# Node normalisation moved from VectorE to ScalarE, turned queries and casts exchanged between the two, and one statistics pass less in the router of a graph layer

## The chip, the cores and the metric

One NeuronCore of a Trainium2 chip runs the whole layer in one launch. The metric is the device time of the launch in microseconds (us). In the tables PE is TensorE (matrix products and transposes), DVE is VectorE, ACT is ScalarE, POOL is GpSimd, which here issues the indirect transfers, and SP is SyncE, which issues most plain transfers.

## What the kernel computes

A layer over 6250 nodes with 256 features each: a layer norm, a graph attention and a linear attention over the same normalised nodes, both added to the input, and then a mixture of eight experts of which each node uses two. Cut to what matters here:

```python
xn = layernorm(x)
# graph attention: h = xn @ W, one row per node, gathered along 206250 edges
h = (xn @ W).reshape(n, 4, 64); h = where(isnan(h), 0, h)
h_l, h_r = (a_l * h).sum(-1), (a_r * h).sum(-1)
# linear attention
y = xn / max(norm(xn), 1e-12) * g_pre * 16
q, k, v = split(y @ w_qkv, 3)                 # 128 columns each
q = softmax(q over the 32 of a head) * scale;  k = softmax(k over the nodes)
mix = rmsnorm((q @ context(k, v)) @ w_out + b_out, g_out) + xn
x = x + graph_attention + mix
# experts
u = layernorm(x)
weights, idx = top_2(softmax(u @ Wr + br))
v2 = layernorm(u)                             # the experts' own norm, on u
x = x + sum(weights * expert(idx, v2))        # 256 -> 1024 -> gelu -> 256
```

## The kernel before

The nodes lie in 49 tiles of 128 (`NT`), `X` holds them in SBUF. The program has six stages, one after the other. Engines inside a stage run in parallel and wait for one another by semaphores; the order on each engine is the order in which its code is written, and no planner changes it.

1. The edges are sorted on DVE.
2. `nodes` first takes the statistics of all tiles (`bn_stats`, L659). Then comes the **projection loop**, two tiles (`u` = 0 and 1) per turn. For tile t+2 DVE makes the normalised tile `xn` (L696) and adds it to `X` (L698). PE turns `xn` (L814, into `ps_t`), ACT copies it out (L582, `turned_copy`), PE multiplies it by the two weights (L820 into `ps_g`, L822 into `ps_q`; below "products"), ACT copies `ps_g` (L594) and `ps_q` (L595) out, DVE compares (L712) and keeps the heads (L714), forms the two sums per head (L717 to L721) and finishes the row (L722), which ACT stores by a DMA (L575, `store_row`). On PE the order is: transposes of tile t+1, then products of tile t. On ACT: store the row of t-1, turned copy of t+1, the copies of t. All tiles of this loop have two buffers.
3. Still in `nodes`: the softmax over nodes and the context (L771 and around), then the **mix loop**: DVE scales a query tile (L780, `q_tile`), PE turns it (L873), ACT copies it out (L630, `keep_q`), PE multiplies it (L882), ACT squares with a sum (L637) and copies (L638).
4. `attention` starts with a short preparation: `breaks` goes to DRAM (four transfers of SP, to `breaks_kept`), PE turns the start marks into `ps_last` (L969), DVE casts them to `last_of` (four casts, L956). After that comes the edge loop, which gathers rows by indirect DMAs of POOL (L1064), 1808 of them.
5. `experts` starts with the router. It works in five chunks of tiles (`CHUNKS`). For a chunk DVE adds the graph part (L1473, L1474), takes statistics (L1477), normalises (L1486, into `acc`), takes statistics of the result (L1493), and from PE's logits chooses two experts and a place for each node (L1504 to L1549). ACT makes `d_v`, two copies of each tile normalised twice (L1440), and POOL scatters them into the experts' slots, two scatters per tile (L1415, 98 in all).
6. The experts' matrix products.

Of the kernel before, what the change touches and what calls it, by code (L numbers as in the profile page):

```python
# [9 lines left out]
ALU = mybir.AluOpType  # L10
# [49 lines left out]
def first_then_rest(engine, turns, body):  # L60

    body(0)
    with engine.Fori(1, turns) as i:
        body(i)
# [407 lines left out]
def nodes(nc, v):  # L472
# [8 lines left out]
    with ExitStack() as s:  # L481
# [18 lines left out]
        rms = carve(NT)  # L500
        xn = carve(2 * D).rearrange("p (b c) -> p b c", b=2)
# [40 lines left out]
        names = ("weights_loaded", "moments_done", "sigma_ready", "act_chain", "dve_chain", "normed", "transposed", "xnt_ready",  # L542
# [8 lines left out]
        def _(act):  # L551
# [50 lines left out]
            act.wait_ge(S["normed"], 1)  # L602
            turned_copy(0, 0)
            first_then_rest(act, NT // 2, pair)
# [21 lines left out]
            def keep_q(t, u):  # L626
                act.wait_ge(S["q_t"], t + 1)
                if not isinstance(t, int) or t > 1:
                    act.wait_ge(S["mixed"], t - 1)
                act.activation(qt[:, u, :], ps_t[u][:, 0, :], ACT.Copy).then_inc(S["q_t_kept"], 1)  # L630

            def mix_tile(i, u):
                t = i * 2 + u
                if not isinstance(t, int) or t + 1 < NT:
                    keep_q(t + 1, 1 - u)
# [9 lines left out]
            keep_q(0, 0)  # L645
# [9 lines left out]
        def _(dve):  # L655
# [18 lines left out]
            c.link(dve.tensor_tensor(rms, rms, rstd, ALU.mult))  # L674
# [4 lines left out]
            for k in range(KC):  # L679
                c.link(dve.tensor_scalar(w_all[:, k, GW:GW + QW], w_all[:, k, GW:GW + QW], gpre[:, k:k + 1], None, ALU.mult))  # L680
# [10 lines left out]
            def norm(t, u):  # L691
                tt = bass.ds(t, 1)
                if not isinstance(t, int) or t > 1:
                    dve.wait_ge(S["transposed"], t - 1)
                    dve.wait_ge(S["x_plus"], t - 1)
                dve.tensor_scalar(xn[:, u, :], X[:, tt, :].rearrange("p a c -> p (a c)"), mean[:, tt], rstd[:, tt], ALU.subtract, ALU.mult).then_inc(S["normed"], 1)  # L696
                dve.wait_ge(S["normed"], t + 1)
                dve.tensor_tensor(X[:, tt, :].rearrange("p a c -> p (a c)"), X[:, tt, :].rearrange("p a c -> p (a c)"), xn[:, u, :], ALU.add).then_inc(S["x_plus"], 1)  # L698

            def tile(i, u):  # L700
# [3 lines left out]
                if not isinstance(t, int) or t + 2 < NT:  # L704
                    norm(t + 2, u)
# [21 lines left out]

            norm(0, 0)
            norm(1, 1)
            first_then_rest(dve, NT // 2 - 1, pair)  # L730
            pair(NT // 2 - 1)
# [50 lines left out]

            def q_pair(i):
                q_tile(i, 0)
                q_tile(i, 1)

            first_then_rest(dve, NT // 2, q_pair)
            q_tile(NT // 2, 0)

# [18 lines left out]
        def _(pe):  # L808
# [28 lines left out]

            transposes(0, 0)
# [54 lines left out]
def attention(nc, v):  # L893
# [13 lines left out]
    with ExitStack() as s:  # L907
# [4 lines left out]
        with ExitStack() as s2:  # L912
# [7 lines left out]
            ps_last = [pb(s2, f"ps_last{i}", [P, 512]) for i in range(GP)]  # L920
            turned, last_turned, chain, ranks_made, breaks_made, kept = (sem(n) for n in (
# [13 lines left out]
            def _(dve):  # L935
# [14 lines left out]
                for u in range(GP):  # L950
                    now = ps[u][:].bitcast(I32).rearrange("p (k i) -> p k i", k=GT)[:, :, 0:NP]
                    dve.wait_ge(turned, u + 1)
                    c.link(dve.tensor_scalar(columns[:, :, u * GT:(u + 1) * GT].rearrange("p i k -> p k i"), now, (1 << COLBITS) - 1, None, ALU.bitwise_and))
                for u in range(GP):
# [3 lines left out]
                c.done(1)  # L958
# [338 lines left out]
def experts(nc, v):  # L1297
# [11 lines left out]
    CHUNKS = (7, 12, 12, 11, 7)  # L1309
# [6 lines left out]
    with ExitStack() as s:  # L1316
# [8 lines left out]
        with ExitStack() as s2:  # L1325
            moment_names = ("mean1", "rstd1", "var1", "sig1", "mean2", "rstd2", "var2", "sig2", "shift2")
            mean1, rstd1, var1, sig1, mean2, rstd2, var2, sig2, shift2 = (sb(s2, "f_" + n, [P, NT]) for n in moment_names)
# [3 lines left out]
            stats = sb(s2, "f_stats", [P, 2, NT, 6])  # L1331
# [33 lines left out]
                     "ut_kept", "logits_done", "logits_shifted", "prob_made", "shifts_made", "counted", "count_summed", "weights_turned",  # L1365
# [55 lines left out]
            def _(act):  # L1421
# [11 lines left out]
                def normed_twice(c):  # L1433
                    act.wait_ge(S["shifts_made"], c + 1)
                    if uses(c):
                        act.wait_ge(S[f"dispatched{c % 2}"], uses(c))
                    for j in range(CHUNKS[c]):
                        t = FIRST[c] + j
                        for n in range(2):
                            act.activation(v_tile[:, c % 2, j, n, 0:D], acc[:, t, 0:D], ACT.Identity, bias=shift2[:, t:t + 1],  # L1440
                                           scale=rstd2[:, t:t + 1]).then_inc(S["doubled"], 1)

                sigma(0, var1, sig1, 1)
                for c in range(len(CHUNKS)):
                    keep_turned(c)
                    sigma(c, var2, sig2, 2)
                    if c + 1 < len(CHUNKS):
                        sigma(c + 1, var1, sig1, 1)
                    act.wait_ge(S["logits_shifted"], c + 1)
                    act.activation(prob[:, tiles(c), :], prob[:, tiles(c), :], ACT.Exp).then_inc(S["prob_made"], 1)  # L1450
                    normed_twice(c)

            @block.vector
            def _(dve):
# [4 lines left out]
                def moments(c, n, mean, dev, var):  # L1459
                    st = stats[:, n - 1, tiles(c), :]  # L1460
                    mean, dev, var = mean[:, tiles(c)], dev[:, tiles(c)], var[:, tiles(c)]
# [6 lines left out]
                    dve.tensor_scalar(var, var, LN_EPS, None, ALU.add).then_inc(S[f"f_moments{n}"], 1)  # L1468

                def finished(c):  # L1470
# [5 lines left out]
                    for t in range(FIRST[c], FIRST[c + 1]):  # L1476
                        last = tick(dve.bn_stats(stats[:, 0, t, :], X[:, t, :]))  # L1477
                    need(last)
                    moments(c, 1, mean1, rstd1, var1)

                def normed(c):
# [3 lines left out]
                    def u(t):  # L1485
# [14 lines left out]
                def shifted(c):  # L1500
# [7 lines left out]
                    link(dve.reciprocal(rstd2[:, tiles(c)], sig2[:, tiles(c)]))  # L1508
                    dve.scalar_tensor_tensor(shift2[:, tiles(c)], mean2[:, tiles(c)], -1.0, rstd2[:, tiles(c)], ALU.mult, ALU.mult).then_inc(S["shifts_made"], 1)
# [400 lines left out]
```

## Time and profile before

| | us |
|---|---|
| three timed runs | 4295.23, 4297.71, 4297.90 |
| median | 4297.71 |
| the profiled execution's own time | 4298.61 |
| its span, first to last instruction | 4296.8 |

| engine | busy us | share of the span |
|---|---|---|
| DVE | 3152.7 | 73% |
| PE | 2600.1 | 61% |
| POOL | 2043.4 | 48% |
| ACT | 1971.6 | 46% |

No engine is busy throughout, since the stages have different limits. A share over the whole span therefore says little about one stage; the rows below are taken from the stages that the change touches, and each reads as: start or line, duration, engine, line of the code, operation, what is written and read, and in brackets how long the engine had been idle and what ended that. The mean granted TensorE clock over the span is 0.804 of full speed, where 0.5 is 1.2 GHz and 1.0 is 2.4 GHz.

### The profile page before, as it was taken

What the parts mean: (1) busy time and instruction counts of PE and PEld (TensorE: products, weight loads), DVE (VectorE), ACT (ScalarE), POOL (GpSimd) and SP (SyncE); (2) the same over time, 40 slices, a digit from 0 to 9 for tenths busy, and PEclk for the clock granted to TensorE, in tenths of its full rate; (3) what the DMA queues carried; (4) which work ended last, traced back from release to release, by engine and by line L of the source; (5) the groups of instructions that cost most, each with busy time, mean ns of one, the idle gap of its engine ahead of it and who ended that gap; (6) DMA issues with size and microseconds to landing.
All of it is one profiled execution on the core that took longest, in us unless ns stands there. A gap on an engine that the chain in (4) does not pass through costs nothing. (4 is left out here: it accounts for less than half of the span.)

```text
span 4296.8 us, 68904 instructions
## 1 busy us (share of the span) xinstructions
PE 2600.1 (61%) x15059; PEld 2063.2 (48%) x15059; DVE 3152.7 (73%) x8116; ACT 1971.6 (46%) x6009; POOL 2043.4 (48%) x2038
## 2 busy tenths in 40 slices
PE   0011147463666666666666666666666428999996
PEld 0011124242544444444444545444555428999996
DVE  7998987826667666767666667666666847888885
ACT  3000012251555454555555555555555446777774
POOL 0000000004777777777777777777776361222221
PEclk9975568775788888888787788788877558999998
DMA  2000000003444444444444444444443237777775
GB/s 75 0 0 0 0 28 27 17 0 124 132 132 132 136 132 132 133 135 133 132 136 132 131 131 136 133 131 132 136 132 113 83 133 204 218 209 208 218 209 162
DMA packets 257696, 503.72 MB, mean 117 GB/s; under 512 B 57260, under 2 KB 163574, under 8 KB 256704
## 3 DMA queue, kind: packets, MB, share of 16 engines
q0 software_dynamic: 107616, 268.44, 23.4%
q1 hardware_dynamic: 140896, 222.28, 16.4%
q10 hardware_dynamic: 8960, 11.04, 0.8%
q14 instruction: 209, 1.71, 0.1%
q8 instruction: 15, 0.25, 0.0%
HBM read 452.74 MB, written 54.33 MB: 118 GB/s over the span
## 5 line engine op out<-in xcount | busy, mean ns | idle before, releaser
L1064 POOL DMA_INDIRECT rows<-table,indices x1808 | 1752.7, 969 | 1559.3 <-DMA indices<-columns 1008.6
L1291 PE MATMUL ps_sum<-rows,keys 128*128 128x265 f32 x3616 | 1218.8, 493 | 355.6 <-ACT rows L1096 332.1
L1291 PEld LDWEIGHTS ps_sum<-rows,keys 128*128 128x128 f32 x3616 | 837.7, 244 | 588.6 <-ACT rows L1096 269.4
L1096 ACT ACTIVATE rows<-rows 128x64 f32<-128x64 f32 x3616 | 907.5, 336 | 0.0
L1194 DVE SCALAR_TENSOR_TENSOR acc<-acc,scale,part 128x65 f32 x1808 | 401.2, 283 | 73.2 <-DVE part L1187 17.6
L1267 PE MATMUL ps_turned<-identb,in_row_t 128*128 128x128 bf16 x1808 | 207.1, 246 | 407.6 <-ACT keys L1090 328.9
L1716 POOL DMA_INDIRECT sums<-acc,token_i x112 | 179.4, 1601 | 552.0 <-DVE acc L1791 525.2
L1267 PEld LDWEIGHTS ps_turned<-identb,in_row_t 128*128 128x128 bf16 x1808 | 137.9, 111 | 545.7 <-ACT keys L1090 393.9
L1864 PE MATMUL ps_y<-w_parts,hid 128*128 128x256 f32 x2688 | 337.4, 285 | 10.8 <-DVE hid L1825 7.8
L1852 PE MATMUL ps_h<-xt,w_parts 128*128 128x256 f32 x2688 | 334.4, 284 | 13.0 <-DVE xt L1813 13.0
L1077 ACT ACTIVATE hr_kept<-rows 128x64 f32<-128x64 f32 x113 | 36.4, 322 | 659.2 <-DMA rows<-table,indices 659.2
L1864 PEld LDWEIGHTS ps_y<-w_parts,hid 128*128 128x128 f32 x2688 | 325.6, 192 | 23.9 <-DVE hid L1825 23.0
L1852 PEld LDWEIGHTS ps_h<-xt,w_parts 128*128 128x128 f32 x2688 | 329.1, 193 | 13.3 <-issue 13.3
L1205 DVE TENSOR_TENSOR rows<-rows,ps_sum 128x512 f32<-128x512 f32 x452 | 308.8, 683 | 4.1 <-issue 0.2
L1090 ACT ACTIVATE keys<-ps_turned 128x512 f32<-128x512 bf16 x452 | 263.2, 582 | 68.5 <-PE ps_turned L1267 65.9
L1753 ACT ACTIVATE acc<-ps_h,b1t 128x256 f32<-128x256 f32 x448 | 212.0, 474 | 179.0 <-PE ps_h L1852 170.1
L1133 DVE TENSOR_TENSOR_SCAN ps_hr<-lane_breaks,ps_hr 16x512 f32<-16x512 f32 x113 | 137.2, 1214 | 178.8 <-PE ps_hr L1253 177.9
L1085 ACT ACTIVATE rows<-below 128x64 f32<-128x64 f32 x113 | 36.2, 320 | 432.6 <-DVE below L1155 432.6
L1127 DVE COPY left<-left_parts 128x12 bf16 x452 | 92.3, 204 | 185.3 <-issue 185.2
L1187 DVE TENSOR_TENSOR part<-ps_sum,scale 128x260 f32<-128x260 f32 x452 | 192.4, 426 | 41.6 <-issue 16.9
L1769 DVE TENSOR_TENSOR w_parts<-acc,w_parts 128x1024 fp32r<-128x1024 f32 x112 | 132.3, 1222 | 73.9 <-ACT w_parts L1728 73.9
L279 ACT ACTIVATE acc<-ps_across 128x512 f32<-128x512 f32 x14 | 8.4, 597 | 375.2 <-PE ps_across L459 375.2
(347 smaller groups left out, 4054.0 us busy)
## 6 DMA issues: line engine op xcount, KB each, us to landing
acc<-in_L_ffn_W_dram SPq DMA_DIRECT2D x112, 1024.0 KB, 5.5
ranks<-ranks_kept SPq DMA_DIRECT2D x113, 512.0 KB
rows<-table,indices POOLq DMA_INDIRECT x1808
acc<-in_slots SPq DMA_DIRECT2D x56, 258.0 KB
table<-acc ACTq DMA_DIRECT2D x49, 130.0 KB, 1.9
X<-in_x_dram SPq DMA_DIRECT2D x6, 1024.0 KB
breaks_kept<-breaks SPq DMA_DIRECT2D x4, 1024.0 KB, 7.0
lane_breaks<-breaks_kept SPq DMA_DIRECT2D x113, 32.0 KB
```

What stands on the lines that cost most here:

```text
L1064: pool.indirect_dma_start(rows[:, u, t, 0:TW], None, table, bass.IndirectOffsetOnAxis(indices[:, u, t:t + 1], 0)).then_inc(S[f"gathered{u} ...
L1090: act.activation(in_row[:, g * GT:(g + 1) * GT, :].rearrange("p k r -> p (k r)"), ps_turned[:], ACT.Copy).then_inc(S["in_row_kept"], 1)
L1096: act.activation(heads[:, t, h, 0:HD], heads[:, t, h, 0:HD], ACT.Copy, scale=heads[:, t, h, HD:HP]).then_inc(S["last_messages_made"], 1)
L1187: dve.tensor_tensor(part[:, g % 2], ps_sum[:, g, 0:TW].rearrange("p (h c) -> p h c", h=HEADS), scale[:, 1, :, g:g + 1].broadcast_to([P, HE ...
L1194: dve.scalar_tensor_tensor(a, a, scale[:, 0, h, g:g + 1], part[:, g % 2, h, :], ALU.mult, ALU.add).then_inc(S["acc_added"], 1)
L1205: dve.tensor_tensor(heads[:, t:t + VT, :, 0:HD], heads[:, t:t + VT, :, 0:HD], weights[:, g].unsqueeze(3).broadcast_to([P, VT, HEADS, HD]), ...
L1267: ins = pe.transpose(ps_turned[:, k * P:(k + 1) * P], in_row_t[:, u, t * P:(t + 1) * P], identb[:])
L1291: ins = pe.matmul(ps_sum[:, g, 0:TW + HEADS + 1], in_row[:, g * GT + k, :], rows[:, u, g * GT + k, 0:TW + HEADS + 1], start=(k == 0), stop ...
L1716: pool.indirect_dma_start(sums, bass.IndirectOffsetOnAxis(token_i[:, u, j:j + 1], 0), slot_out[:, u, j, :], None, compute_op=ALU.add).then ...
L1753: act.activation(hid_full[:, f, :], ps_h[f % HB][:, 0:SG], ACT.Gelu, bias=b1t[:, bass.ds(e * FC + f, 1)]).then_inc(S["gelu_done"], 1)
L1852: ins = pe.matmul(ps_h[f % HB][:, 0:SG], w1_parts[:, u, a, k, f * P:(f + 1) * P], xt[:, u, b, k, :], start=(n == 0 and k == 0), stop=(n == ...
L1864: ins = pe.matmul(ps_y[u][:, j, :], hid[:, a, f, j * P:(j + 1) * P], w2_parts[:, u, b, f, :], start=(f == 0 and n == 0), stop=(f == FC - 1 ...
```

## The change

Four parts, in three stages.

**A, projection loop.** `norm` moves from DVE to ACT. `xn` becomes one ACTIVATE with a scale and a bias per partition, `xn = rstd*X + shift`, and `X` another, `X = gain*X + shift`, where `gain = rstd + 1` and `shift = -mean*rstd` come from two small DVE operations ahead of the loop. On ACT `norm(t+2)` stands behind the two copies of tile t. PE waits once, ahead of its first transposes, for the loaded and the scaled weights.

```diff
-            act.wait_ge(S["normed"], 1)
+            act.wait_ge(S["norm_shifts"], 1)
+            norm(0, 0)
+            norm(1, 1)
             turned_copy(0, 0)
...
+            def norm(t, u):
+                tt = bass.ds(t, 1)
+                xt = X[:, tt, :].rearrange("p a c -> p (a c)")
+                if not isinstance(t, int) or t > 1:
+                    act.wait_ge(S["transposed"], t - 1)
+                act.activation(xn[:, u, :], xt, ACT.Identity, bias=shift[:, tt], scale=rstd[:, tt]).then_inc(S["normed"], 1)
+                act.wait_ge(S["normed"], t + 1)
+                act.activation(xt, xt, ACT.Identity, bias=shift[:, tt], scale=gain[:, tt]).then_inc(S["x_plus"], 1)
...
                 act.activation(h_raw[:, u, :], ps_g[u][:, 0:GW], ACT.Copy).then_inc(S["h_copied"], 1)
                 act.activation(qkv[:, bass.ds(t, 1), 0:QW].rearrange("p a c -> p (a c)"), ps_q[u][:, 0:QW], ACT.Copy,
                                scale=rms[:, bass.ds(t, 1)]).then_inc(S["qkv_kept"], 1)
+                if not isinstance(t, int) or t + 2 < NT:
+                    norm(t + 2, u)
...
-                dve.tensor_scalar(xn[:, u, :], X[:, tt, :].rearrange("p a c -> p (a c)"), mean[:, tt], rstd[:, tt], ALU.subtract, ALU.mult).then_inc(S["normed"], 1)
-                dve.wait_ge(S["normed"], t + 1)
-                dve.tensor_tensor(X[:, tt, :].rearrange("p a c -> p (a c)"), X[:, tt, :].rearrange("p a c -> p (a c)"), xn[:, u, :], ALU.add).then_inc(S["x_plus"], 1)
...
+            c.tick(dve.tensor_scalar(gain, rstd, 1.0, None, ALU.add))
+            c.publish(dve.scalar_tensor_tensor(shift, mean, -1.0, rstd, ALU.mult, ALU.mult), S["norm_shifts"], 1)
...
+            pe.wait_ge(S["weights_loaded"], 160)
+            pe.wait_ge(S["weights_scaled"], KC)
             transposes(0, 0)
```

ACT's turn of the projection loop, one tile of the two, before:

```order
L575 ISA
L575 DMA table<-acc 128x260
L579 REGISTER_ALU
L582 ACTIVATE acc<-ps_t 128x256
L594 ACTIVATE acc<-ps_g 128x256
L595 ISA
L595 ACTIVATE qkv<-ps_q,acc 128x384
```

and after the change, where L577 is the DMA, L593 the turned copy, L605 and L606 the two copies, L585 `xn` and L587 `X`:

```order
L577 ISA
L577 DMA table<-acc 128x260
L593 ACTIVATE acc<-ps_t 128x256
L605 ACTIVATE acc<-ps_g 128x256
L606 ISA
L606 ACTIVATE qkv<-ps_q,acc 128x384
L585 ISA x2
L585 ACTIVATE acc<-X,acc 128x256
L586 REGISTER_ALU
L587 ISA
L587 ACTIVATE X<-X,acc 128x256
```

The two normalising instructions of tile t+2 now stand behind the copies of tile t, and those read what the products of tile t wrote; PE's own order is as before.

**B, mix loop.** `keep_q`, the copy of the turned queries out of PSUM, moves from ACT to DVE, where it alternates with `q_tile`, one tile behind it.

```diff
+            def keep_q(t, u):
+                dve.wait_ge(S["q_t"], t + 1)
+                if not isinstance(t, int) or t > 1:
+                    dve.wait_ge(S["mixed"], t - 1)
+                dve.tensor_copy(qt[:, u, :], ps_t[u][:, 0, :]).then_inc(S["q_t_kept"], 1)
+
             def q_pair(i):
-                q_tile(i, 0)
                 q_tile(i, 1)
+                keep_q(i * 2, 0)
+                q_tile(i + 1, 0)
+                keep_q(i * 2 + 1, 1)
```

DVE's turn of the mix loop before, where both rows of work are `q_tile`:

```order
L780 ISA
L780 REGISTER_ALU
L780 TENSOR_TENSOR acc<-qkv,acc 128x128
L780 ISA x2
L780 TENSOR_TENSOR acc<-qkv,acc 128x128
L63 REGISTER_ALU
L63 COMPARE_AND_BRANCH
```

and after, with `q_tile` at L775 and `keep_q` at L782:

```order
L775 ISA x2
L775 TENSOR_TENSOR acc<-qkv,acc 128x128
L781 REGISTER_ALU
L782 COPY acc<-ps_t 128x128
L773 ISA
L775 ISA
L775 REGISTER_ALU
L775 TENSOR_TENSOR acc<-qkv,acc 128x128
L779 REGISTER_ALU
L782 COPY acc<-ps_t 128x128
L63 REGISTER_ALU
L63 COMPARE_AND_BRANCH
```

DVE has four operations a turn in place of two; ACT keeps the square and the copy.

**C, attention's preparation.** The four casts of `ps_last` to `last_of` move from DVE to ACT.

```diff
-                for u in range(GP):
-                    dve.wait_ge(last_turned, u + 1)
-                    c.link(dve.tensor_copy(last_of[:, :, u * GT:(u + 1) * GT].rearrange("p i k -> p k i"),
-                                           ps_last[u][:].rearrange("p (k i) -> p k i", k=GT)[:, :, 0:NP]))
...
+            @block.scalar
+            def _(act):
+                for u in range(GP):
+                    act.wait_ge(last_turned, u + 1)
+                    act.activation(last_of[:, :, u * GT:(u + 1) * GT].rearrange("p i k -> p k i"),
+                                   ps_last[u][:].rearrange("p (k i) -> p k i", k=GT)[:, :, 0:NP], ACT.Copy).then_inc(last_kept, 1)
```

**D, router.** The second statistics are no longer taken from the normalised tiles. Their variance is the first variance (without the epsilon) times `rstd1` twice, their mean is taken as zero, so that `d_v` is a copy with a scale and no bias. The chunks are smaller at the start and larger at the end. On ACT the second square root comes ahead of the turned copies.

```diff
-    CHUNKS = (7, 12, 12, 11, 7)
+    CHUNKS = (6, 10, 12, 12, 9)
...
-                            act.activation(v_tile[:, c % 2, j, n, 0:D], acc[:, t, 0:D], ACT.Identity, bias=shift2[:, t:t + 1],
-                                           scale=rstd2[:, t:t + 1]).then_inc(S["doubled"], 1)
+                            act.activation(v_tile[:, c % 2, j, n, 0:D], acc[:, t, 0:D], ACT.Copy, scale=rstd2[:, t:t + 1]).then_inc(S["doubled"], 1)
...
+                    sigma(c, var2, sig2, 2)
                     keep_turned(c)
-                    sigma(c, var2, sig2, 2)
...
-                    u(FIRST[c])
-                    for t in range(FIRST[c], FIRST[c + 1]):
-                        if t + 1 < FIRST[c + 1]:
-                            u(t + 1)
-                        dve.wait_ge(S["u_made"], t + 1)
-                        last = tick(dve.bn_stats(stats[:, 1, t, :], acc[:, t, 0:D]))
-                    need(last)
-                    moments(c, 2, mean2, rstd2, var2)
+                    spread = var2[:, tiles(c)]
+                    link(dve.tensor_tensor(spread, spread, rstd1[:, tiles(c)], ALU.mult))
+                    link(dve.tensor_tensor(spread, spread, rstd1[:, tiles(c)], ALU.mult))
+                    dve.tensor_scalar(spread, spread, LN_EPS, None, ALU.add).then_inc(S["f_moments2"], 1)
```

DVE's first chunk, after the graph part has been added and its statistics taken, begins after the change so (L1493 is the reciprocal, L1500 the normalisation of a tile, L1483 the next chunk's first addition):

```order
L1493 RECIPROCAL f_rstd<-f_sig 128x6
L1496 TENSOR_TENSOR f_var<-f_var,f_rstd 128x6
L1497 TENSOR_TENSOR f_var<-f_var,f_rstd 128x6
L1498 TENSOR_SCALAR f_var<-f_var 128x6
L1500 TENSOR_SCALAR acc<-X,f_mean,f_rstd 128x256 x6
L1483 TENSOR_TENSOR acc<-acc,den 128x40x64
```

Before, seven normalisations alternated there with seven passes of statistics (L1493 of the kernel before) and were followed by seven small operations.

## Rows read from the trace of the kernel before

**Rows 1.** Busy us by stretch (window: length, busy of engines, granted clock, DMA).

```profile
576.00:812.00 236.00, 167.07 (x490) 96.44 (x490) 182.87 (x491) 55.65 (x147) 0.00 (x0) 0.83 0.08 27
592.00:596.00 4.00, 3.75 (x9) 1.70 (x8) 3.25 (x10) 0.61 (x3) 0.00 (x0) 0.61 0.06 21
```

**Rows 2.** Groups of the projection loop: busy us, mean ns, idle before and its releasers.

```profile
L696 DVE TENSOR_SCALAR acc<-X,acc 128x256 f32 (+1 forms) x49 | 20.3, 415 | 25.4 <-DVE acc L722 25.4
L582 ACT ACTIVATE acc<-ps_t 128x256 f32<-128x256 f32 x49 | 18.9, 387 | 176.0 <-DVE acc L722 110.6 <-PE ps_q L822 59.8 <-DVE acc L696 5.3
```

**Rows 3.** Timeline of DVE in the projection loop: start us, duration us.

```profile
586.95 0.42 DVE L712 TENSOR_TENSOR acc<-acc,ps_g 128x256 f32<-128x256 f32 x1
...
787.86 0.42 DVE L712 TENSOR_TENSOR acc<-acc,ps_g 128x256 f32<-128x256 f32 x1
...
790.72 0.17 DVE L722 TENSOR_SCALAR acc<-acc 128x4 f32 x1
...
792.93 0.42 DVE L712 TENSOR_TENSOR acc<-acc,ps_g 128x256 f32<-128x256 f32 x1
...
804.70 0.17 DVE L722 TENSOR_SCALAR acc<-acc 128x4 f32<-128x4 f32 x1
...
806.30 0.42 DVE L712 TENSOR_TENSOR acc<-acc,ps_g 128x256 f32<-128x256 f32 x1 [1.04 <-ACT acc L594]
```

**Rows 4.** Timeline of ACT: copies of one tile, and normalisations with two pointers in the router.

```profile
595.39 0.39 ACT L582 ACTIVATE acc<-ps_t 128x256 f32<-128x256 f32 x1 [3.64 <-PE ps_q L822]
...
595.93 0.59 ACT L595 ACTIVATE qkv<-ps_q,acc 128x384 f32 x1
...
3413.36 11.88 ACT L1440 ACTIVATE d_v<-acc,f_shift,f_rstd 128x256 f32<-128x256 f32 x24
```

**Rows 5.** Timeline of PE in the projection loop.

```profile
586.20 0.44 PE L814 MATMUL ps_t<-ident,acc 128*128 128x128 f32 x2 [1.58 <-DVE acc L696]
...
590.95 0.44 PE L814 MATMUL ps_t<-ident,acc 128*128 128x128 f32 x2 [1.91 <-DVE acc L696]
...
592.47 2.76 PE L822 MATMUL ps_q<-acc 128*128 128x384 f32 x4
...
763.49 0.44 PE L814 MATMUL ps_t<-ident,acc 128*128 128x128 f32 x2 [0.61 <-DVE acc L696]
...
764.63 1.45 PE L822 MATMUL ps_q<-acc 128*128 128x384 f32 x4
...
792.22 0.44 PE L814 MATMUL ps_t<-ident,acc 128*128 128x128 f32 x2 [2.30 <-DVE acc L696]
...
793.62 2.77 PE L822 MATMUL ps_q<-acc 128*128 128x384 f32 x4
```

**Rows 6.** Timelines of PE and DVE in the mix loop.

```profile
905.48 0.33 PE L873 MATMUL ps_t<-ident,acc 128*128 128x128 f32 x1
...
907.58 0.32 PE L873 MATMUL ps_t<-ident,acc 128*128 128x128 f32 x1
...
906.07 0.29 DVE L780 TENSOR_TENSOR acc<-qkv,acc 128x128 f32 x1 [1.10 <-PE ps_t L873]
```

**Rows 7.** Casts on DVE, and SP's waits from 985 to 1020 (total, times, longest).

```profile
1000.55 8.28 DVE L956 CAST last_of<-ps_last 128x452 bf16<-128x452 f32 x4
...
SPq L912 <- DMA breaks_kept<-breaks: 8.3, 1, 8.3
...
SPq L912 <- PEq L912: 2.0, 1, 2.0
```

**Rows 8.** Timelines of POOL and DVE in the router.

```profile
3400.54 3.35 POOL L1415 DMA_INDIRECT in_slots<-d_v,d_slot  x1 [0.30 <-issue]
...
3421.20 0.97 POOL L1415 DMA_INDIRECT in_slots<-d_v,d_slot  x1 [7.54 <-ACT d_v L1440]
...
3365.01 0.20 DVE L1483 RECIPROCAL f_rstd<-f_sig 128x7 f32<-128x7 f32 x1 [0.28 <-ACT f_sig L1424]
...
3370.86 3.35 DVE L1473 TENSOR_TENSOR acc<-acc,den 128x3072 f32<-128x3072 f32 x1
```

More of the change, by code:

```diff
@@ L500, in nodes @@
         rms = carve(NT)
+        shift = carve(NT)
+        gain = carve(NT)
         xn = carve(2 * D).rearrange("p (b c) -> p b c", b=2)
@@ L600, in pair @@
                 tile(i, 1)
-            act.wait_ge(S["normed"], 1)
+            act.wait_ge(S["norm_shifts"], 1)
+            norm(0, 0)
+            norm(1, 1)
             turned_copy(0, 0)
-            first_then_rest(act, NT // 2, pair)
+            first_then_rest(act, NT // 2 - 1, pair)
+            pair(NT // 2 - 1)
             tile(NT // 2, 0)
@@ L624, in _ @@
             ktile_exp(NT // 2, 0)
[L626 to L630, printed above, removed]
             def mix_tile(i, u):
                 t = i * 2 + u
-                if not isinstance(t, int) or t + 1 < NT:
-                    keep_q(t + 1, 1 - u)
                 act.wait_ge(S["mixed"], t + 1)
@@ L726, in pair @@
                 tile(i, 1)
[L728 to L731, printed above, removed]
+            first_then_rest(dve, NT // 2, pair)
             tile(NT // 2, 0)
@@ L781, in q_tile @@
                                   qkv[:, bass.ds(t, 1), 0:HID].rearrange("p a (h d) -> p (a h) d", h=MH), sums, ALU.mult).then_inc(S["q_scaled"], 1)
+            def keep_q(t, u):
[3 more added lines that the diff above has]
+                dve.tensor_copy(qt[:, u, :], ps_t[u][:, 0, :]).then_inc(S["q_t_kept"], 1)
             def q_pair(i):
-                q_tile(i, 0)
                 q_tile(i, 1)
+                keep_q(i * 2, 0)
+                q_tile(i + 1, 0)
+                keep_q(i * 2 + 1, 1)
+            q_tile(0, 0)
             first_then_rest(dve, NT // 2, q_pair)
-            q_tile(NT // 2, 0)
+            keep_q(NT - 1, 0)
             dve.wait_ge(S["mix_sigma"], 1)
@@ L1325, in experts @@
         with ExitStack() as s2:
-            moment_names = ("mean1", "rstd1", "var1", "sig1", "mean2", "rstd2", "var2", "sig2", "shift2")
-            mean1, rstd1, var1, sig1, mean2, rstd2, var2, sig2, shift2 = (sb(s2, "f_" + n, [P, NT]) for n in moment_names)
+            moment_names = ("mean1", "rstd1", "var1", "sig1", "rstd2", "var2", "sig2")
+            mean1, rstd1, var1, sig1, rstd2, var2, sig2 = (sb(s2, "f_" + n, [P, NT]) for n in moment_names)
             den = sb(s2, "den", [P, NT, HEADS])
@@ L1457, in _, with moments @@
                 link, tick, need = c1.link, c1.tick, c1.need
-                def moments(c, n, mean, dev, var):
-                    st = stats[:, n - 1, tiles(c), :]
-                    mean, dev, var = mean[:, tiles(c)], dev[:, tiles(c)], var[:, tiles(c)]
+                def moments(c):
+                    st = stats[:, tiles(c), :]
+                    mean, dev, var = mean1[:, tiles(c)], rstd1[:, tiles(c)], var2[:, tiles(c)]
                     tick(dve.tensor_tensor(mean, st[:, :, 1], st[:, :, 4], ALU.add))
@@ L1467, in moments @@
                     link(dve.scalar_tensor_tensor(var, var, 1.0 / D, dev, ALU.mult, ALU.add))
-                    dve.tensor_scalar(var, var, LN_EPS, None, ALU.add).then_inc(S[f"f_moments{n}"], 1)
+                    dve.tensor_scalar(var1[:, tiles(c)], var, LN_EPS, None, ALU.add).then_inc(S["f_moments1"], 1)
                 def finished(c):
@@ L1476, in finished @@
                     for t in range(FIRST[c], FIRST[c + 1]):
-                        last = tick(dve.bn_stats(stats[:, 0, t, :], X[:, t, :]))
+                        last = tick(dve.bn_stats(stats[:, t, :], X[:, t, :]))
                     need(last)
-                    moments(c, 1, mean1, rstd1, var1)
+                    moments(c)
                 def normed(c):
@@ L1483, in normed @@
                     link(dve.reciprocal(rstd1[:, tiles(c)], sig1[:, tiles(c)]))
[L1485 to L1495 removed]
+                    spread = var2[:, tiles(c)]
+                    link(dve.tensor_tensor(spread, spread, rstd1[:, tiles(c)], ALU.mult))
+                    link(dve.tensor_tensor(spread, spread, rstd1[:, tiles(c)], ALU.mult))
+                    dve.tensor_scalar(spread, spread, LN_EPS, None, ALU.add).then_inc(S["f_moments2"], 1)
+                    for t in range(FIRST[c], FIRST[c + 1]):
+                        dve.tensor_scalar(acc[:, t, 0:D], X[:, t, :], mean1[:, t:t + 1], rstd1[:, t:t + 1], ALU.subtract, ALU.mult).then_inc(S["u_made"], 1)
                 def each(a, c):
@@ L1507, in shifted @@
                     dve.wait_ge(S["f_sigma2"], c + 1)
-                    link(dve.reciprocal(rstd2[:, tiles(c)], sig2[:, tiles(c)]))
-                    dve.scalar_tensor_tensor(shift2[:, tiles(c)], mean2[:, tiles(c)], -1.0, rstd2[:, tiles(c)], ALU.mult, ALU.mult).then_inc(S["shifts_made"], 1)
+                    dve.reciprocal(rstd2[:, tiles(c)], sig2[:, tiles(c)]).then_inc(S["scales_made"], 1)
                 def choose(c, values, n):
```

24 lines of the change are left out of this document (9 added, 15 removed).

## The prediction

> **What bounds the kernel now.** I read the busy times by stretch first, then the groups of the projection loop, then the timelines of one tile on DVE, ACT and PE. The gathers of the edge loop and the experts' products keep their instructions, so only four places can move the time.
>
> In the projection loop (576 to 812) DVE is busy 182.87 of 236 us and PE 167.07, at a mean granted clock of 0.83 [rows 1]; ACT is idle in front of its turned copy for 176.0 us, of which 110.6 end with DVE's last row operation and 59.8 with PE [rows 2]. So two chains take turns. One is DVE and ACT: row finished (the end of L722), store, turned copy, copy of `ps_g`, comparison L712, and DVE's work up to the next finished row. The other is PE whenever its clock is at the lower level, 1.2 GHz: of the stretch 592 to 596 it is busy 3.75 of 4 us at a granted clock of 0.61 [rows 1].
>
> From one L712 to the next the loop takes 4.784 us: 586.95 to 787.86 are 42 tiles [rows 3]. A tile of PE, from the start of its transposes to the end of its products, takes 2.59 us at 2.4 GHz (763.49 to 766.08). Of the 46 that start from 586.20 to 801.24, 25 are like it, 2.59 to 2.85. The other 21 take 3.74 to 4.47, since the clock stood at the lower level for a part of them; their mean is 4.19, the first is that of 590.95 with 4.28, the last that of 792.22 with 4.17 [rows 5]. Today such a slow tile mostly fits into the pause behind it, because PE's next transposes wait for DVE's L696 and not for PE's own products [rows 5].
>
> **The change part by part. A, normalisation on ACT.** Without L696 and L698 DVE's turn from L712 to a finished row stays: 787.86 to 790.89, 3.03 us. From the finished row to the next L712 the tail of the loop, where nothing is normalised any more, shows what ACT's path alone takes: 804.87 to 806.30, 1.43, against 2.04 at 790.89 to 792.93 [rows 3]. So the chain of DVE and ACT comes down to 4.46 a tile, a gain of 0.32, and 45 tiles of that are -14.6. ACT has the room: its 55.65 us over 49 tiles are 1.14 a tile [rows 1], and two more of 0.59 make 2.3.
>
> But `xn` of tile t+2 now stands on ACT behind the two copies of tile t, and these wait for the products of t. PE has the transposes of t+2 in front of the products of t+1. That closes a ring that is not there today: products end; ACT's first copy starts 0.16 later (ACT starts at 595.39 where L822 ended at 595.23); 0.27 to the second copy (half of the 0.54 from 595.39 to 595.93); 0.49 to the next start (its 0.58 less an overlap of 0.1, as 24 of L1440 in 11.88 show a step of 0.49); 0.59 for `xn`, from L1440's form with two pointers; and some 0.07 to PE, about half of the 0.16 [rows 4, 5]. Sum 1.58, the pause that PE cannot avoid. With a fast tile the ring is 1.58 + 2.59 = 4.17, under 4.46 and so hidden. With a slow tile it is 1.58 + 4.19 = 5.77, nothing hides it, and the 21 slow tiles each lose 1 us against 4.784.
>
> What the loop costs thus hangs on the clock. If the clock falls in as many tiles as today, a tile takes (25 x 4.46 + 21 x 5.77)/46 = 5.06, and 45 of them are +12.4. If it never falls, -14.6. Before slow tiles the trace shows pauses of PE of 1.91 (ahead of 590.95) and more; the tile after the pause of 1.58 at 586.20 ran fast [rows 5]. After the change a fast tile leaves a pause of 4.46 - 2.59 = 1.87, in every tile, which is next to the 1.91. I therefore take the mixed clock and +12.4; the bounds are -14.6 and, with all tiles slow, 45 x (5.77 - 4.784) = +44.
>
> The Trainium skill bears on this in "TensorE: Matmul & The Clock Gate", section "HAM oscillation": bursts of matmuls with waits between them make the clock drop and the slow start is paid for again and again, and the advice is to arrange the loop so that PE does not wait. The trace agrees that it swings (0.61 beside a mean of 0.83, [rows 1]). By the rule the change, which ties every burst to ACT's work on the one before, keeps the swings; without it the loop would give the -14.6.
>
> "ScalarE: Activation LUTs", "Rules for kernel authors", also speaks against A: multiplications and additions belong on VectorE. The trace agrees in size, 415 ns for L696 against 0.59 for ACT's form; the 0.17 lies on the ring and would be 21 x 0.17 = 3.6 us of the price, if ACT's form were as quick as DVE's.
>
> The start of the loop: PE waits for DVE's scaled weights and ACT's first `xn` in place of DVE's first, behind fewer small operations of DVE (0.17 us each by the smallest, L722 [rows 3]; about eight less, two or three more): -1, between 0 and -2.
>
> **B, turned queries on DVE.** One turn (two tiles) of the mix loop takes 2.10, 905.48 to 907.58 on PE, and DVE waits 1.10 in it for PE [rows 6]. After, DVE has four operations of 0.29 (I take L780's, the nearest of that size), and a loop turn that costs it 0.61 where it stands on the path (2.04 less 1.43, [rows 3]): 1.77. ACT loses two copies and has less than that. With 0.03 for handing over, 1.80; 20 to 21 turns run at the higher clock, -6. Bounds: to 1.6, about -10; and if each of the four also waits 0.26 for PE, 1.16 + 4 x 0.26 + 0.61 = 2.81, about +15.
>
> **C, casts on ACT.** L956 holds DVE for 8.28 from 1000.55, to 1008.83. But SP in the same place waits 8.3 us for the transfer of `breaks_kept`, and behind that only 2.0 for the engines [rows 7]. With the casts gone from DVE the transfer ends last: -2.0. Bounds: 0, if ACT's four casts are half again as long and start late, and -2.
>
> **D, router.** The path to the first scatter is DVE's. L1483 to the next chunk's L1473 is 3365.01 to 3370.86, 5.85 for seven tiles with their second statistics [rows 8]. After: four small operations of 0.2 and six normalisations at some 0.35, 2.9, so -2.95. The next chunk's two additions, 3.35 each for twelve tiles [rows 8], are for ten: -1.1, and two statistics less, -0.7. One tile less in chunk 0 saves a seventh of its two additions of 2.0 and its statistics, -0.9. Sum -5.7. POOL then stands idle for 7.54 once, before chunk 1 [rows 8]; chunk 1's own preparation shrinks by about 5 us and it starts some 10 earlier, against 5.7 and two scatters less in front (12 for 14, 1.27 each), so that the idle time falls by about 2.5. Against that, scatters that lie beside DVE's additions are stretched, 3.35 in place of 0.97 [rows 8]; chunks 2 to 4 hold 33 tiles in place of 30 and their additions stretch by some 1.5 more. Sum -6.7, from -3 (the idle time stays, and 3 us are given back to the collisions) to -8.5. Moving the square root ahead on ACT and the copy with one pointer for two cost nothing: POOL needs 2.54 a tile for two scatters, ACT 1.2.
>
> Sum on the profiled execution's 4298.61: -1 + 12.4 - 6 - 2.0 - 6.7 = -3.3, 4295.3. It lies 0.9 above the median of the timed runs, 4297.71, so I forecast 4294.
>
> **The rivals.** First, the clock stays at 2.4 GHz through the projection loop. For it: a tile in step has equal pauses of 1.87, none of them as long as the 2.30 ahead of the slow tile at 792.22 [rows 5]. Against it: 1.91 preceded slow tiles. It gives -1 - 14.6 - 6 - 2 - 6.7 = -30.3, 4268 and 4267 by the median. Second, and slower than before: the ring holds PE at the lower clock in most tiles. With every tile slow the sum is -1 + 44 - 14.7 = +28, 4326. It decides from the point where A's loop costs what the rest saves and 0.2% beyond: about 25 us, 5.34 a tile, two thirds of the tiles slow. Against it, a slow tile's own pause is 1.58, the same as that of 586.20, behind which a fast tile came [rows 5]. Third, B's handovers take effect one after the other: +15 in place of -6, 4315; against it, `q_tile` of the next tile stands between and covers PE's turn. That D's chunks collide more is within D's bounds.
>
> **How the numbers follow.** Mixed clock 0.50, with its own range of 4284 to 4305; full clock 0.30; mostly slow 0.13; the mix loop slower 0.07. About 0.2% (8.6 us) is what a measurement here tells from no change, so 4289 and 4306 are the limits. Faster: 0.29 of the second case and 0.09 of the first, 0.38. Slower: 0.12, 0.04 and 0.02, 0.18. The rest, 0.44, is no change. The range 4264 to 4310 leaves out about 0.15 above, the most of the last two cases, and 0.05 below.
>
> **What would show it.** In the projection loop of the changed kernel: L712's successor at 5.06 us a tile on average, 4.46 in fast stretches and about 5.8 in slow ones, PE's transposes released by ACT's `xn`, and a pause of 1.58 behind slow products. A steady 4.46 with the clock at 1.00 would make the forecast wrong towards 4267. In the mix loop, turns of 1.80. At 1007, SP released by the transfer with no wait behind it. In the router, a first scatter 5.7 earlier than 37.7 us after the stage's begin and one idle stretch of about 5 us. I would be wrong in another way if ACT's two new operations took much longer than 0.59, or if DVE's own operations slowed down beside them.

## The result and the profile after

The changed kernel takes 4264.01 us (median of four runs, 4259.75 to 4265.07) against 4297.81 for the kernel before on the same chip: 0.9921 of it, with an interval of 0.9903 to 0.9938. That is 33.8 us faster. The forecast was 4294, no change; the time lies at the lower end of the range, 4264 to 4310, and close to the first rival, 4267. Its profiled execution took 4264.50, span 4262.5, mean granted clock 0.826 (0.804 before).

Where the time came from, by the starts of the same operations in both traces (us):

| stretch, from and to | before | after | gain |
|---|---|---|---|
| start of the first statistics | 554.18 | 554.57 | -0.4 |
| from there to tile 1's comparison | 32.77 | 31.25 | 1.5 |
| 45 tiles of the projection loop (4.778 and 4.387 each) | 215.00 | 197.42 | 17.6 |
| from tile 46 to the softmax | 11.56 | 11.16 | 0.4 |
| softmax and context, to the first scaled queries | 81.95 | 81.92 | 0.0 |
| mix loop, to the norm's first operation | 55.41 | 46.22 | 9.2 |
| the addition to `X`, to the first operation of `attention` | 37.00 | 36.94 | 0.1 |
| preparation of `attention`, to the first gather | 25.01 | 22.40 | 2.6 |
| edge loop, to the router's first operation | 2341.07 | 2345.02 | -3.9 |
| router, to the end of the last scatter | 179.96 | 173.50 | 6.5 |
| experts | 762.89 | 762.10 | 0.8 |

The stretches of parts A to D thus give 19.5, 9.2, 2.6 and 6.5 us, and the edge loop, whose instructions are the same, takes 3.9 back.

The projection loop after, as busy times by stretch (length; PE, PEld, DVE, ACT, POOL; granted clock; DMA), answers to [rows 1]:

```profile
576.00:640.00 64.00, 39.90 (x145) 24.48 (x144) 40.39 (x116) 31.53 (x72) 0.00 (x0) 0.96 0.08 27
640.00:700.00 60.00, 36.73 (x139) 22.46 (x138) 39.53 (x110) 29.74 (x69) 0.00 (x0) 1.00 0.09 30
700.00:780.00 80.00, 47.80 (x180) 29.28 (x180) 53.19 (x146) 40.87 (x93) 0.00 (x0) 1.00 0.09 31
```

From 584 to the end of the loop at 784, the clock stands at the upper level throughout. There is no slow tile after the first. PE's timeline in the middle of the loop answers to [rows 5]:

```profile
766.90 0.44 PE L818 MATMUL ps_t<-ident,acc 128*128 128x128 f32 x2 [1.69 <-ACT acc L585]
767.18 1.03 PE L824 MATMUL ps_g<-acc 128*128 128x256 f32 x4
768.04 1.45 PE L826 MATMUL ps_q<-acc 128*128 128x384 f32 x4
771.23 0.44 PE L818 MATMUL ps_t<-ident,acc 128*128 128x128 f32 x2 [1.74 <-ACT acc L585]
771.52 1.13 PE L824 MATMUL ps_g<-acc 128*128 128x256 f32 x4
772.49 1.45 PE L826 MATMUL ps_q<-acc 128*128 128x384 f32 x4
```

PE is released by ACT's `xn` (L585), as forecast, but its pauses (its idle time ahead of the next transposes, in brackets) are 1.69 to 1.75 from 600 on, not 1.87, and alike from tile to tile. Two small differences make up the 0.13. PE's work on a tile is 2.59 in one buffer and 2.71 in the other (766.90 to 769.49, 771.23 to 773.94), where 2.59 was taken for both. And the chain of ACT and DVE is shorter than 4.46, as ACT and DVE show:

```profile
597.93 0.34 ACTq L577 DMA_DIRECT2D table<-acc  x1
598.45 0.38 ACT L593 ACTIVATE acc<-ps_t 128x256 f32<-128x256 f32 x1 [2.08 <-PE ps_q L826]
602.34 0.34 ACTq L577 DMA_DIRECT2D table<-acc  x1
602.79 0.38 ACT L593 ACTIVATE acc<-ps_t 128x256 f32<-128x256 f32 x1 [1.98 <-PE ps_q L826]
599.14 0.42 DVE L710 TENSOR_TENSOR acc<-acc,ps_g 128x256 f32<-128x256 f32 x1 [0.50 <-ACT acc L605]
602.00 0.17 DVE L720 TENSOR_SCALAR acc<-acc 128x4 f32 x1
603.48 0.42 DVE L710 TENSOR_TENSOR acc<-acc,ps_g 128x256 f32<-128x256 f32 x1 [0.91 <-ACT acc L605]
```

From the issue of the store to the turned copy it is 0.52 in one tile of a turn and 0.45 in the other. From the finished row (602.17) to the next comparison (603.48) it is 1.31, where the tail of the kernel before had shown 1.43 [rows 3]. That comparison comes 4.34 after the one at 599.14; in the other tile of the turn it is 4.44.

In the mix loop a turn takes 1.70 (PE's transposes, which answer to [rows 6]), and DVE's loop turn costs 0.31:

```profile
883.11 0.32 PE L879 MATMUL ps_t<-ident,acc 128*128 128x128 f32 x1
884.81 0.32 PE L879 MATMUL ps_t<-ident,acc 128*128 128x128 f32 x1
885.37 0.69 PE L888 MATMUL ps_g<-acc 128*128 128x256 f32 x2 [0.24 <-ACT qkv L646]
884.07 0.29 DVE L775 TENSOR_TENSOR acc<-qkv,acc 128x128 f32 x1 [0.31 <-issue]
```

In the preparation of `attention`, SP's waits answer to [rows 7]: the transfer is as long as before and the wait for the engines behind it is 0.2 in place of 2.0.

```profile
SPq L918 <- DMA breaks_kept<-breaks: 8.3, 1, 8.3
SPq L918 <- PEq L918: 0.2, 1, 0.2
```

In the router, POOL's first scatter, a stretched one and the first scatter of chunk 1 answer to [rows 8]:

```profile
3358.55 1.02 POOL L1426 DMA_INDIRECT in_slots<-d_v,d_slot  x1 [29.68 <-DVE d_v L1553]
...
3362.44 3.27 POOL L1426 DMA_INDIRECT in_slots<-d_v,d_slot  x1 [0.30 <-issue]
...
3382.68 1.06 POOL L1426 DMA_INDIRECT in_slots<-d_v,d_slot  x1 [4.66 <-ACT d_v L1451]
```

The idle time ahead of chunk 1 is 4.66 in place of 7.54, as forecast ("about 5").

### The profile page after: what moved, and what is told of

Its sections match the earlier page's. It is cut to its first block and busy times, and to the rows that moved or that the text cites. A ratio compares the mean times of both kernels' runs of the same rounds, so it can differ in the third digit from the quotient of the medians.

```text
span 4262.5 us, 68833 instructions
## 1 busy us (share of the span) xinstructions
PE 2526.9 (59%) x15059; PEld 2031.0 (48%) x15059; DVE 3097.6 (73%) x7991; ACT 2013.2 (47%) x6062; POOL 2050.7 (48%) x2038
## 5 line engine op out<-in xcount | busy, mean ns | idle before, releaser
L1302 PE MATMUL ps_sum<-rows,keys 128*128 128x265 f32 x3616 | 1194.0, 485 | 418.4 <-ACT rows L1107 358.7
L1302 PEld LDWEIGHTS ps_sum<-rows,keys 128*128 128x128 f32 x3616 | 824.4, 240 | 644.8 <-ACT rows L1107 272.6
L1278 PE MATMUL ps_turned<-identb,in_row_t 128*128 128x128 bf16 x1808 | 192.6, 234 | 382.4 <-ACT keys L1101 346.0
```

Of the source, the lines that this page charges most:

```text
L1278: ins = pe.transpose(ps_turned[:, k * P:(k + 1) * P], in_row_t[:, u, t * P:(t + 1) * P], identb[:])
L1302: ins = pe.matmul(ps_sum[:, g, 0:TW + HEADS + 1], in_row[:, g * GT + k, :], rows[:, u, g * GT + k, 0:TW + HEADS + 1], start=(k == 0), stop ...
```

## The experiments

The question was why the clock did not fall, and whether the ring that the forecast rests on is there at all.

**More work for VectorE.** Three kernels lengthen DVE's turn of a projection tile by products that repeat part of its work and change no value; `c.turn` counts the chained operations of a turn and goes up with them. The smallest:

```diff
-                c.turn(t, 5)
+                c.turn(t, 6)
...
+                c.link(dve.tensor_tensor(prod[:, 0:HD], row_tile[:, u, 0, 0:HD], a_both[:, 0:HD], ALU.mult))
                 for n in range(2):
```

> The changed kernel with one small product more (64 columns, about 0.2 us with its wait) in VectorE's turn of each projection tile. A tile of the changed kernel takes 4.39 us on average, TensorE pauses 1.7 in it and the granted clock stands at 1.00 from 584 to 792. Theory 1 (the ring from the products over ScalarE's normalisation back to the transposes exists, but shows only when the clock falls, and the clock falls when the pauses become as long as in the kernel before, 1.91 and more): the pause becomes about 1.9, the border; either 4.6 us a tile at 1.00, or some slow tiles near 5.8 and a mean clock under 0.95. Theory 2 (the clock stays because the pauses are now even, whatever their length): 4.6 us a tile, clock 1.00.

The other two, with `for n in (0, 0, 1):` and `for n in (0, 0, 1, 1):` in place of `for n in range(2):`

> The changed kernel with one of VectorE's two products of a projection tile computed twice, about 0.45 us more in its turn. Theory 1: the pause is about 2.2, as long as those of the kernel before ahead of slow tiles; the clock falls again in part of the tiles, slow tiles take about 5.8 us because the ring is then the longer way, and the mean tile is 5.2 to 5.4, 0.35 to 0.55 above the 4.84 of the added work alone (16 to 25 us over 45 tiles). Theory 2: 4.84 us a tile at a clock of 1.00, nothing beyond the added work.

> The changed kernel with both of VectorE's products of a projection tile computed twice, about 0.9 us more. Theory 1: pauses of 2.6 at full clock, the clock falls in half of the tiles or more; slow tiles are still held by the ring at about 5.8, the mean tile is 5.4 to 5.7, above the 5.3 of the added work alone. Theory 2: 5.3 us a tile at a clock of 1.00.

Measured: 4297.93, 4305.12 and 4315.44 (one run each; the kernel before took 4301.56 on this chip). The tiles, by the comparisons of tile 1 and tile 46, take 5.045, 5.129 and 5.456 us. The smallest addition lengthens a fast tile by 0.26 (4.59 and 4.70, for 4.33 and 4.44 in the changed kernel), but the mean tile by 0.66, 30 us in the loop, and so eats nearly the whole gain. PE's timeline with the smallest addition shows how:

```profile
625.73 0.44 PE L819 MATMUL ps_t<-ident,acc 128*128 128x128 f32 x2 [2.00 <-ACT acc L585]
...
630.44 0.44 PE L819 MATMUL ps_t<-ident,acc 128*128 128x128 f32 x2 [2.00 <-ACT acc L585]
630.71 1.65 PE L825 MATMUL ps_g<-acc 128*128 128x256 f32 x4
632.16 2.57 PE L827 MATMUL ps_q<-acc 128*128 128x384 f32 x4
636.15 0.44 PE L819 MATMUL ps_t<-ident,acc 128*128 128x128 f32 x2 [1.43 <-ACT acc L585]
```

```profile
640.00:700.00 60.00, 39.49 (x120) 23.00 (x120) 37.47 (x108) 26.56 (x59) 0.00 (x0) 0.86 0.07 24
```

The pauses of fast tiles are 2.00, the clock falls during the products of 630.44 (4.29 for the tile), and the next transposes wait 1.43 behind them for ACT's `xn`, which had waited for those products. The slow tile takes 5.71, 630.44 to 636.15. The granted clock is 0.86. Theory 1 holds for all three in that the clock falls again and the ring shows behind each slow tile. It said 5.2 to 5.4 and 5.4 to 5.7 us a tile for the second and third (5.13 is a little under, 5.46 inside). Theory 2, with 4.6, 4.84 and 5.3 at a clock of 1.00, falls.

How often the clock falls does not follow the length of the pause, though. Of 46 tiles, 18, 14 and 18 are slow in the three kernels, where the pauses of fast tiles are 2.00, 2.20 and 2.65; theory 1 had said half or more for the last.

**The normalisation one tile ahead.** Under the same small addition, ACT makes `xn` of tile t+3 behind the copies of tile t.

```diff
-                if not isinstance(t, int) or t + 2 < NT:
-                    norm(t + 2, u)
+                if not isinstance(t, int) or t + 3 < NT:
+                    norm(t + 3, 1 - u)
...
             turned_copy(0, 0)
+            norm(2, 0)
```

> The run with one small product more on VectorE (4297.93 us, clock down to 0.86 in the projection loop, 5.1 us a tile, pauses of 1.43 behind slow products that end with ScalarE's normalisation) with the normalisation moved one tile ahead on ScalarE: behind the copies of tile t stands that of tile t+3. TensorE's transposes then never wait for the products just done. Ring theory: the ring is gone, the slow tiles fit into the pause again as in the kernel before, 4.6 to 4.7 us a tile whatever the clock does, about 4275 us. Rival (slow products are the price by themselves, at the lower clock TensorE's own time sets the pace): the time stays near 4298.

Measured: 4287.55 where the kernel before took 4304.11 (it took 4301.56 beside the run without the step). The tile takes 4.645 in place of 5.045, and this with a clock that swings still more:

```profile
640.00:700.00 60.00, 42.80 (x127) 26.77 (x126) 40.50 (x117) 28.82 (x65) 0.00 (x0) 0.81 0.08 29
```

```profile
656.13 1.20 PE L826 MATMUL ps_g<-acc 128*128 128x256 f32 x4 [2.16 <-ACT acc L593]
657.13 2.77 PE L828 MATMUL ps_q<-acc 128*128 128x384 f32 x4
659.69 0.63 PE L820 MATMUL ps_t<-ident,acc 128*128 128x128 f32 x2
660.64 1.13 PE L826 MATMUL ps_g<-acc 128*128 128x256 f32 x4 [0.32 <-ACT acc L593]
```

Behind the slow products of 656.13 the transposes start at once, and the next products 0.32 after them, since the turned copy is by then the last thing they need. The ring was the price, 0.40 a tile or 18 us in 45; the slow clock alone costs the loop nothing that can be seen, since 4.645 is the mean of the two fast tiles of the run without the step, 4.59 and 4.70. The whole gained less than the loop, as the edge loop of this execution was 3.5 longer and the kernel before 2.6 slower on this chip.

**Part A alone.** The kernel before with A's edits only.

> The kernel before with part A alone (normalisation on ScalarE). By the stages of the two traces the projection loop gives 19.5 us of the 34.3. Theory 1 and theory 2 both expect 4278 plus or minus 3, with the clock at 1.00 through the projection loop, since nothing of B, C and D lies in it. If A depends on another part, the time differs from that by more than 4.

Measured: 4279.96, 0.9952 of the kernel before (0.9935 to 0.9968), 21.6 us less; 4.388 a tile and a clock of 1.00 from 600 on. A stands by itself.

**The chunks of before.** `CHUNKS` set back to 7, 12, 12, 11, 7, all else as changed.

> The changed kernel with the chunks of the kernel before, 7 12 12 11 7; the derived second statistics stay. The router's scatters ended 6.5 us earlier by the two traces. If the statistics alone carry that, the gain stays within 1 us. If the smaller first chunk carries the start, the first scatter comes about 2 us later (a tile less in chunk 0 and two less in chunk 1 were costed at 2.7) and POOL's idle time ahead of chunk 1 shrinks with two more scatters in front, so that 1 to 2 us of the end are lost: 4265 to 4266.

Measured: 4267.87 (4304.11 for the kernel before there). From the router's first operation, the first scatter comes at 34.75 (31.65 with the new chunks, 37.61 before), but the last ends at 173.74 (173.50 and 179.96). POOL's start shows why:

```profile
3363.97 1.04 POOL L1426 DMA_INDIRECT in_slots<-d_v,d_slot  x1 [32.78 <-DVE d_v L1553]
...
3389.12 1.06 POOL L1426 DMA_INDIRECT in_slots<-d_v,d_slot  x1 [2.42 <-ACT d_v L1451]
```

The first scatter comes 3.1 later, but then POOL waits 2.42 ahead of chunk 1 in place of 4.66, and its six stretched scatters (six in either kernel) take 0.7 less. The chunks thus carry 0.2 of the 6.5 us, and the rest of D 6.2: the derived statistics, with the copy that has a scale alone and the earlier square root, which were not run apart.

**The store behind the copies.** In the changed kernel ACT stores the row of tile t-1 ahead of everything of tile t, and so waits there for DVE. Here it comes last; in the second kernel the normalisation is also one tile ahead.

```diff
-                if later or u:
-                    store_row(i if u else i - 1, 1 - u)
...
                     norm(t + 2, u)
+                if later or u:
+                    store_row(i if u else i - 1, 1 - u)
```

> The changed kernel with ScalarE's store of the row of tile t-1 behind the copies and the normalisation of tile t, in place of ahead of them. ScalarE's copies then no longer wait for VectorE's finished row. Ring theory: now the ring sets the pace in every tile, 1.43 of pause and 2.6 to 2.7 of work at full clock, 4.1 us a tile in place of 4.39, about 13 us less, 4251; with pauses this short the clock stays at 1.00. Rival (VectorE and the store set the pace in the changed kernel, and the ring is far from closing): 3.5 us a tile, about 4225.

> The run with the store behind the copies, and the normalisation one tile ahead as well. Ring theory: without the ring and without the store in front, VectorE is busy almost throughout, 3.03 from the comparison to the finished row and some 0.4 to the next, 3.4 to 3.6 us a tile, 36 to 44 us less than the changed kernel, 4220 to 4228. Rival (something else, such as the two buffers of a tile, holds the loop above 4): 4245 to 4255, the same as with the store alone.

Measured: 4257.37 and 4239.90, which is 0.9894 (0.9877 to 0.9910) and 0.9853 (0.9837 to 0.9870) of the kernel before. A tile takes 4.126 and 3.785. With the store alone, PE shows the ring as the pace of every tile, at full clock:

```profile
652.55 0.44 PE L818 MATMUL ps_t<-ident,acc 128*128 128x128 f32 x2 [1.43 <-ACT acc L585]
...
656.77 0.44 PE L818 MATMUL ps_t<-ident,acc 128*128 128x128 f32 x2 [1.52 <-ACT acc L585]
```

With both, DVE is what remains, with a loop turn in every second tile:

```profile
655.23 0.27 DVE L708 MEMSET acc<- 128x256 f32 x1 [0.59 <-DVE acc L721]
655.62 0.42 DVE L711 TENSOR_TENSOR acc<-acc,ps_g 128x256 f32<-128x256 f32 x1
...
659.17 0.42 DVE L711 TENSOR_TENSOR acc<-acc,ps_g 128x256 f32<-128x256 f32 x1
...
663.19 0.42 DVE L711 TENSOR_TENSOR acc<-acc,ps_g 128x256 f32<-128x256 f32 x1
```

3.55 and 4.02 us. The ring theory's 4.1 for the first was right; its 3.4 to 3.6 for the second, and with it 4220 to 4228, had left DVE's turn of the loop out. This second kernel is the fastest of the study, 64 us under the kernel before.

**Part C and the edge loop.** The edge loop took 2341.1 in the profiles of the kernel before and with A alone, and 2344.6 to 2351.6 in the changed kernel and all that were built on it but one. So C was put alone on the kernel before, and taken from the changed kernel and from the fastest one; the kernel before was run again.

> The kernel before once more, for its edge loop: from POOL's first gather to the router's first VectorE operation it took 2341.1 us in the profile before and 2341.1 with part A alone, but 2345.0 in the changed kernel and 2344.6 to 2351.6 in the six runs built on it. If the part C or B makes the edge loop longer, this is again 2341 plus or minus 1.5; if it is chance between executions, it may be anywhere from 2341 to 2351.

> The kernel before with part C alone (casts on ScalarE). By SP's waits the preparation is 1.9 to 2.0 us shorter. If C itself makes the edge loop longer, the loop takes 2345 to 2351 and the whole is 2 to 8 us slower than before; if not, 2341 and 2 us faster.

> The changed kernel without part C (casts back on VectorE). If C makes the edge loop longer, the loop is back at 2341 and the whole 2 to 8 us faster than the changed kernel; if C is only its 1.9 us, the whole is 2 us slower than the changed kernel and the edge loop stays at 2345 or more.

> The run with the store behind the copies and the normalisation one tile ahead (0.9853 of the kernel before), without part C. If C makes the edge loop longer, 2 to 8 us faster than that, 0.984 of the kernel before; if not, 2 us slower, 0.986.

Measured: edge loops of 2339.2, 2340.3, 2344.3 and 2344.2 us. C alone leaves the loop short, and without C it stays long; C is not the cause. C alone does shorten the preparation, to 22.46 from 25.03, but the whole is 0.9997 of the kernel before (0.9988 to 1.0007): those 2.6 us can be seen in the trace and not in the times. Without C the changed kernel is at 0.9929 and the fastest at 0.9868 (0.9852 to 0.9885), no difference to the same with C.

The one exception is the kernel with the largest addition to DVE, which holds A to D as they are: its edge loop took 2341.0, as short as before, with POOL's gathers at 970 ns.

```profile
L1075 POOL DMA_INDIRECT rows<-table,indices x1808 | 1753.2, 970 | 1580.9 <-DMA indices<-columns 1030.2 <-issue 545.5 <-PE ps_sum L1302 5.2
```

In the other kernels built on the changed one the 1808 gathers take 971 to 975 ns, in the kernel before, with A and with C alone 968 to 970; over 1808 that is about the 3 to 10 us by which the loop is longer. Since B and D are in the exception too, neither makes the loop long by itself. Whether it is where the stages before happen to end, or chance between executions, stays open.

The run of the changed kernel without C shows one more thing. Its projection loop is that of the changed kernel, with the same pauses, and yet one of its 46 tiles is slow:

```profile
753.04 0.44 PE L818 MATMUL ps_t<-ident,acc 128*128 128x128 f32 x2 [1.74 <-ACT acc L585]
...
759.00 0.44 PE L818 MATMUL ps_t<-ident,acc 128*128 128x128 f32 x2 [1.52 <-ACT acc L585]
```

The clock falls once behind a pause of 1.74 (0.79 granted from 752 to 760), the tile takes 5.96, and the mean tile of the loop is 4.42 in place of 4.387.

## Why the prediction was wrong

**A, the loop: the step that failed.** The prediction had two cases for the loop, -14.6 with the clock always up and +12.4 with it falling as often as before, and took the second, because a pause of 1.87 stood "next to the 1.91" that came before slow tiles. The trace has 1.69 to 1.75, and there the clock does not fall: the loop took 17.6 less, where 12.4 more had been added up. The pause was 0.13 too long by two of its terms: 4.46 for the chain (4.387 measured, since ACT's path from the finished row took 1.31 in one tile, not the 1.43 of the tail) and 2.59 for PE's work in every tile (2.71 in each second one). The shorter chain is also why the loop gave 17.6 and not only the 14.6 of the rival.

The choice itself rested on too little. In the trace before, five fast tiles stand behind pauses of 1.91 to 2.30, which the prediction did not weigh; the tile of 658.14 takes 2.60, as the next transposes start 1.92 after its end:

```profile
658.14 0.44 PE L814 MATMUL ps_t<-ident,acc 128*128 128x128 f32 x2 [2.30 <-DVE acc L696]
...
662.66 0.44 PE L814 MATMUL ps_t<-ident,acc 128*128 128x128 f32 x2 [1.92 <-DVE acc L696]
```

So 1.91 was no limit. The runs lie on both sides of 1.87: with the loop as changed, no slow tile in three executions (the changed kernel, A alone, the old chunks) and one in a fourth; with 0.26 more, 18 of 46. Whether the clock would have fallen behind even pauses of 1.87 was not run and stays open.

That the whole came so near to the rival's 4267 is in part luck: the loop gave 3.0 and B 3.2 more than the rival had, and the edge loop took 3.9 back.

**A, the ring: right, but hidden.** 1.58 was said for the pause behind slow products, and 1.43 and 1.52 were measured, in the two tiles of a turn, once the clock fell. For a slow tile 5.77 was said, and with the small addition it takes 5.6 on average (5.24 to 5.92). That the mean of that loop, 5.045, is so near to the 5.06 of the mixed case is chance, as its fast tiles take 4.645 and not 4.46, and 18 of 46 are slow and not 21. The mechanism that was priced is there, and the change lies just short of it.

"TensorE: Matmul & The Clock Gate" of the Trainium skill, section "HAM oscillation", had been weighed as the rule that speaks against the change: waits between bursts make the clock swing, at a price each time. Its example waits for DMA, and longer than PE does here. The runs agree in the direction: the changed kernel shortened the waits and the swings ended (1.00 from 584), and the small addition lengthened them and they came back (0.86). They do not agree step by step, as pauses of 2.20 brought fewer slow tiles than 2.00. What they add is that the swing costs this loop only where something waits for the slow products: with the normalisation a tile ahead the clock is 0.81 and the loop no slower.

**A, the start:** -1, and -1.5 measured.

**B:** -6, and -9.2. The loop turn was costed at 0.61 of DVE's time, read from the projection loop; here it is 0.31, so that DVE does not set the pace. What does, PE's product of tile t+2 waiting for ACT's copy of t (the 0.24 ended by L646), gives 1.70 a turn, not 1.80; the rest lies in the first turns, where the clock is at the lower level (2.13 a turn, 878.61 to 880.74, for 2.36 before, 898.80 to 901.16). The handover rival (+15) did not come.

**C:** -2.0, and 1.8 less of SP's wait for the engines (0.2 for 2.0); to the first gather it is 2.6, with C alone as well.

**D:** -6.7, and -6.5. The terms came as told: the first scatter 6.0 earlier (5.7 was said), the idle time ahead of chunk 1 2.9 shorter (2.5), the stretched scatters 2.4 longer in all (1.5). What the chunks have of it was not: their 2.7 of the path to the first scatter are there (3.1), but POOL gives them back ahead of chunk 1 and in the stretched scatters, and 0.2 is left.

**The edge loop** was said to keep its time, and took 3.9 more, for a cause that stays open.

## What to carry to other kernels

Where an operation moves to an engine that first serves the result of the step before, follow the waits once round: a ring that is hidden at the fast clock can be the longest way at the slow one. An estimate that lies as near to such an edge as 1.87 to 1.91 decides nothing; the terms have to be read for every buffer and both tiles of a turn, or both cases kept at nearly the same chance. And an engine that starts its turn with a store waits there for somebody else's end; moving the store behind the copies, and the normalisation a tile ahead, brought the tile from 4.387 to 3.785 here, 27 us in the loop, where the move of the normalisation had given 17.6.

## What the runs showed of the hardware

The granted clock turned on 0.26 us in a tile of 4.4: with pauses of 1.69 to 1.75 it stayed at the upper level in three executions of the loop and fell in one of 46 tiles in a fourth, and with pauses of 2.00 it fell in 18 of 46. A single pause does not decide: 1.92 at the loop's start passed without a fall,

```profile
595.67 0.44 PE L818 MATMUL ps_t<-ident,acc 128*128 128x128 f32 x2 [1.92 <-ACT acc L585]
```

and longer pauses did not bring more falls (14 of 46 at 2.20, 18 at 2.65). What does decide is not shown.

ACT's normalisations, with a scale and a bias per partition, took 0.60 to 0.61 for 256 columns, where L1440 [rows 4] takes 0.586.
